# Expert outputs added into a table of token rows inside the loop, tokens gathered by a list, weights fetched by non-empty rank

### Which function is being tuned?

```python
xf = layer_norm(x)                                  # 625 x 512
h  = xf @ shared_w1 + shared_b1                     # shared expert, hidden 384 (gate and up interleaved)
z  = swiglu5(h, *shared_act) @ shared_w2 + shared_b2
w, idx = top_k(softmax(xf @ gate_w + gate_b), 2)    # 2 of 16 experts for each token
w  = w / w.sum(-1, keepdims=True)
for e in range(16):                                 # what einsum does over all experts
    oe[e] = swiglu5(xf @ expert_w1[e] + expert_b1[e], *expert_act[e]) @ expert_w2[e] + expert_b2[e]
y  = sum over the token's two experts of w * oe
return x + y + z
```

### What does the change do?

There is no table of slots for rows any more. A table of 3,200 entries of 8 bytes (token, weight) is filled by ten indirect transfers and read back as a list. Each block gathers its tokens with the list from `z_rows`, and its output, multiplied by its weights on VectorE (the bias rows on GpSimd), is added by an indirect transfer into `y_rows`, which starts as residual plus shared expert. These indirect transfers are issued by GpSimd; each accumulation waits for the one before. At the end two transfers copy `y_rows` to the output. Expert weights are fetched in the order of a list of the non-empty experts, made after the gate.

```diff
-        slot_in = nc.dram_tensor("slot_in", (BLOCKS * BLOCK, D), F32, kind="Internal").ap()
-        slot_out = nc.dram_tensor("slot_out", (BLOCKS * BLOCK, D), F32, kind="Internal").ap()
+        slot_of_token = nc.dram_tensor("slot_of_token", (BLOCKS * BLOCK, 2), F32, kind="Internal").ap()
+        z_rows = nc.dram_tensor("z_rows", (N + 128, D), F32, kind="Internal").ap()
+        y_rows = nc.dram_tensor("y_rows", (N + 128, D), F32, kind="Internal").ap()
...
 # SyncE
-            sp.wait_ge(vec_filled, RV.count(("x2", GNN, 3, T - 1)))
-            for e in range(ESLOTS):
-                load_expert(e, e)
+            for t in range(T):
+                sp.wait_ge(z_ready, z_count("yf", 0, t + 1))
+                sp.dma_start(z_rows[t * P:(t + 1) * P, :], Z[:, t, :]).then_inc(z_stored, 16)
             sp.wait_ge(routed, 1)
             first_rows(0)
-            sp.wait_ge(slots_filled, 16 * 2 * T)
-            for b in range(2):
-                sp.dma_start(XG[b], slot_in[b * BLOCK:(b + 1) * BLOCK, :]).then_inc(xg_loaded[b], 16)
+            sp.wait_ge(listed, 1)
+            for r in range(ESLOTS):
+                load_expert(expert_of(r), r)
+            sp.wait_ge(lists_filled, 16 * 2 * T)
+            sp.dma_start(LISTS[:, :, :], slot_of_token.rearrange("(b p) c -> p b c", p=BLOCK)).then_inc(lists_loaded, 16)
             sp.wait_ge(vec_filled, RV.count(("sh", T - 1, 0)))
             sp.wait_ge(vec_drained, RV.count(("sh", T - 1, 1)))
             first_rows(1)
+            expert_arrived(0)
+            sp.wait_ge(vec_drained, RV.count(("so", T - 1)))
+            sp.dma_start(y_rows[0:N, :].rearrange("(t p) d -> p t d", p=P), MX[:, :, :]).then_inc(y_begun, 16)
...
-            for e in range(ESLOTS, NE):
-                past = sp.value_load(PAST[0:1, e - ESLOTS:e - ESLOTS + 1], min_val=1, max_val=BLOCKS + 1)
-                sp.wait_ge(ew_loaded[e % ESLOTS], 32 * (e // ESLOTS))
+            for r in range(ESLOTS, NE):
+                e = expert_of(r)
+                past = sp.value_load(PAST[0:1, r - ESLOTS:r - ESLOTS + 1], min_val=1, max_val=BLOCKS + 1)
                 sp.wait_ge(o_filled, past)
-                load_expert(e, e % ESLOTS)
-            for t in range(T):
-                sp.wait_ge(y_ready, t + 1)
-                sp.dma_start(out.rearrange("(t p) d -> p t d", p=P)[:, t, :], MX[:, t, :]).then_inc(y_stored, 16)
-            sp.wait_ge(y_stored, 16 * T)
+                load_expert(e, r % ESLOTS)
+                if r > ESLOTS:
+                    expert_arrived(r - 1)
+            expert_arrived(NE - 1)
+            sp.wait_ge(added, 16 * BLOCKS)
+            sp.dma_start(out[0:HALF, :], y_rows[0:HALF, :]).then_inc(y_stored, 16)
+            sp.wait_ge(y_stored, 32)
...
 # GpSimd
-            for b in range(BLOCKS):
-                pool.dma_start(slot_in[b * BLOCK:(b + 1) * BLOCK, :], zero[:, 0:D]).then_inc(slots_zeroed, 16)
...
+            def gather_tokens(b):
+                if b >= 2:
+                    pool.wait_ge(xt_filled, b - 1)
+                pool.indirect_dma_start(out=XG[b % 2], out_offset=None, in_=z_rows[:, :],
+                                        in_offset=bass.IndirectOffsetOnAxis(ap=SLOT_TOKEN[b], axis=0)).then_inc(xg_loaded[b % 2], 16)
+            def scale_bias(b):
+                pool.wait_ge(row_loaded[b % 3], 48 * (b // 3 + 1))
+                nc.gpsimd.tensor_scalar(EB2[b % 3], EB2[b % 3], SLOT_WEIGHT[b], 1.0, ALU.mult, ALU.mult).then_inc(eb2_scaled, 1)
...
+            for b in range(BLOCKS):
+                if b + 2 < BLOCKS:
+                    gather_tokens(b + 2)
+                if b + 1 < BLOCKS:
+                    scale_bias(b + 1)
+                pool.wait_ge(o_drained, b + 1)
+                if b >= 1:
+                    pool.wait_ge(added, 16 * b)
+                pool.indirect_dma_start(out=y_rows[:, :], out_offset=bass.IndirectOffsetOnAxis(ap=SLOT_TOKEN[b], axis=0),
+                                        in_=OG[b % 2], in_offset=None, compute_op=ALU.add).then_inc(added, 16)
...
 # VectorE, in the loop
                     dve.wait_ge(o_filled, b + 1)
+                    dve.wait_ge(eb2_scaled, b)
                     if b >= 3:
-                        dve.wait_ge(stored[q], 16 * ((b - 1) // 2))
-                    V.tensor_tensor(OG[q], O_BANK[:, :], EB2[(b - 1) % 3], ALU.add).then_inc(o_drained, 1)
+                        dve.wait_ge(added, 16 * (b - 2))
+                    V.scalar_tensor_tensor(out=OG[q], in0=O_BANK[:, :], scalar=SLOT_WEIGHT[b - 1], in1=EB2[(b - 1) % 3],
+                                           op0=ALU.mult, op1=ALU.add).then_inc(o_drained, 1)
```

More of the change, by code:

```diff
@@ L179, in gps_layer @@
         neg1 = sb("neg1", [P, 1])
+        AUX = sb("AUX", [P, T, 2, 2])
+        LISTS = sb("LISTS", [128, BLOCKS, 2])
         WLOW = also("WLOW", [128, WSLOTS, KD, 512], "W")
@@ L240, in gps_layer @@
         consts_ready, zero_ready = sem("consts_ready"), sem("zero_ready")
-        table_zeroed, slots_zeroed = sem("table_zeroed"), sem("slots_zeroed")
+        table_zeroed, spares_zeroed = sem("table_zeroed"), sem("spares_zeroed")
         w_loaded = [sem(f"w_loaded{i}") for i in range(WSLOTS)]
@@ L321, in gps_layer @@
         BLKN = TR[:, 800:825].bitcast(I32)
-        LOADS = TR[:, 1440:1540].rearrange("p (b q) -> p b q", q=ESLOTS)
-        SLOTF4 = TR[:, 928:953]
         PAST = TR[:, 960:976].bitcast(I32)
-        GOT = ARENA[0:P, 0:T * 2 * D].rearrange("p (t c d) -> p t c d", t=T, c=2)
+        LISTE = TR[:, 976:992].bitcast(I32)
+        NZ, RKI, LISTF, RANKB = TR[:, 992:1008], TR[:, 1424:1440], TR[:, 1440:1456], TR[:, 1456:1481]
+        QUAD, PASTF, CMP2 = TR[:, 1488:1513], TR[:, 1520:1536], TR[:, 1536:1936]
+        SLOT_WEIGHT = [LISTS[:, b, 1:2] for b in range(BLOCKS)]
+        SLOT_TOKEN = [LISTS[:, b, 0:1].bitcast(U32) for b in range(BLOCKS)]
         PRM = sb("PRM", [NE + 1, 8])
@@ L331, in gps_layer @@
         ffn_w_loaded, gate_loaded, count_ready, tiles_ready = sem("ffn_w_loaded"), sem("gate_loaded"), sem("count_ready"), sem("tiles_ready")
-        logits_ready, gate_exp, picked_ready, routed, slots_filled = sem("logits_ready"), sem("gate_exp"), sem("picked_ready"), sem("routed"), sem("slots_filled")
+        logits_ready, gate_exp, picked_ready, routed, lists_filled = sem("logits_ready"), sem("gate_exp"), sem("picked_ready"), sem("routed"), sem("lists_filled")
+        lists_begun, lists_cleared, lists_loaded, slots_ready, listed = sem("lists_begun"), sem("lists_cleared"), sem("lists_loaded"), sem("slots_ready"), sem("listed")
+        z_stored, y_begun, added, eb2_scaled = sem("z_stored"), sem("y_begun"), sem("added"), sem("eb2_scaled")
         sgate_ready, ssig_ready, ste_ready = sem("sgate_ready"), sem("ssig_ready"), sem("ste_ready")
@@ L336, in gps_layer @@
         row_loaded, xg_loaded = [sem(f"row_loaded{s}") for s in range(3)], [sem(f"xg_loaded{s}") for s in range(2)]
-        stored = [sem(f"stored{s}") for s in range(2)]
         ew_ready = sem("ew_ready")
@@ L340, in gps_layer @@
         g_ready, u_ready, gu_ready, sig_ready, te_ready, tt_filled, tet_ready = sem("g_ready"), sem("u_ready"), sem("gu_ready"), sem("sig_ready"), sem("te_ready"), sem("tt_filled"), sem("tet_ready")
-        gathered = [sem(f"gathered{t}") for t in range(T)]
-        o_filled, o_drained, y_ready, y_stored = sem("o_filled"), sem("o_drained"), sem("y_ready"), sem("y_stored")
+        o_filled, o_drained, y_stored = sem("o_filled"), sem("o_drained"), sem("y_stored")
         XT_BANK, H_BANK, TT_BANK, O_BANK = [banks[0], banks[1]], [banks[2:4], banks[4:6]], banks[6], banks[7]
@@ L384, in moment_count @@
             return T * (n - 2) + tiles
+        HALF = 313
         SPLIT = 112
@@ L868, in _, with expert_of @@
                     sp.dma_start(SB1, A["L0_ffn_shared_b1"].partition_broadcast(P)).then_inc(ffn_w_loaded, 16)
+            def expert_of(r):
+                return sp.value_load(LISTE[0:1, r:r + 1], min_val=0, max_val=NE - 1)
             def load_expert(e, slot):
-                sp.dma_start(EW1[:, slot], A["L0_ffn_expert_w1"][e].rearrange("(k p) n -> p k n", p=128))\
+                sp.dma_start(EW1[:, slot], A["L0_ffn_expert_w1"][bass.ds(e, 1)].rearrange("o (k p) n -> p (o k) n", p=128))\
                     .then_inc(ew_loaded[slot], 16)
-                sp.dma_start(EW2[:, slot], A["L0_ffn_expert_w2"][e].rearrange("(k p) n -> p k n", p=128))\
+                sp.dma_start(EW2[:, slot], A["L0_ffn_expert_w2"][bass.ds(e, 1)].rearrange("o (k p) n -> p (o k) n", p=128))\
                     .then_inc(ew_loaded[slot], 16)
@@ L880, in first_rows, with expert_arrived @@
                 sp.dma_start(EACT[b].unsqueeze(1), act_table[bass.ds(e, 1)].partition_broadcast(128)).then_inc(row_loaded[b], 16)
-            sp.wait_ge(vec_filled, RV.count(("x2", GNN, 3, T - 1)))
-            for e in range(ESLOTS):
-                load_expert(e, e)
+            def expert_arrived(r):
```

(92 more changed lines are left out.)

### What does the profiler show before the change?

How to read it: one execution, slowest core, us unless ns; L and a number is a source line. 1 busy time by engine, 2 the same in 40 slices (tenths; PEclk the granted TensorE clock), 3 DMA queues, 4 the chain that set the end, 5 groups by cost and what they waited for, 6 DMA issues and landing times.

```text
span 1356.7 us, 15282 instructions
## 1 busy us (share of the span) xinstructions
PE 1173.8 (87%) x5625; PEld 867.7 (64%) x5625; DVE 770.0 (57%) x1439; ACT 471.0 (35%) x862; POOL 280.9 (21%) x221
## 2 busy tenths in 40 slices
PE   3998987999998989999937899899988898878991
PEld 2945567998864557998925677698875454434540
DVE  7456767666725756444539999564366343322442
ACT  2346535332344644442304555463211111111110
POOL 6004000002345554444412222100003000000003
PEclk9998998999998999999968899899979999888995
DMA  9954001112320111323370441223155367789434
GB/s 237 267 175 187 1 0 62 63 63 63 87 64 1 2 2 33 95 64 69 90 176 3 97 105 25 67 76 138 32 210 164 94 229 236 257 302 314 139 111 125
DMA packets 106920, 153.55 MB, mean 113 GB/s; under 512 B 51203, under 2 KB 51325, under 8 KB 106223
## 3 DMA queue, kind: packets, MB, share of 16 engines
q1 hardware_dynamic: 39294, 84.87, 17.7%
q0 software_dynamic: 49296, 39.51, 13.8%
q10 hardware_dynamic: 18258, 28.22, 6.7%
HBM read 122.55 MB, written 29.77 MB: 112 GB/s over the span
## 4 chain that ended last, share of the span: by engine, by line
PE 64%; DVE 19%; ACT 6%; DMA 5%; issue 4%; POOL 1%; ACTq 1%; SPq 0%; POOLq 0%; DVEq 0%
PE bank L451 16%; PE bank L706 12%; PE bank L783 8%; PE bank L516 4%; PE bank L440 4%; PE bank L800 4%; PE bank L522 2%; PE bank L540 2%; DVE YT L1578 2%; DMA EWS<-in_L_ffn_expert_w_dram 2%; PE bank L733 2%; DVE TRB L1447 2%; DVE YT L1553 1%; PE bank L563 1%; DMA W<-slot_in 1%
## 5 line engine op out<-in xcount | busy, mean ns | idle before, releaser
L947 POOL DMA_INDIRECT pair_table<-EA,idx x80 | 170.9, 2137 | 385.1 <-issue 198.2
L451 PE MATMUL bank<-YHIGH,WHIGH 128*128 128x314 f32 (+1 forms) x576 | 181.2, 315 | 12.4 <-DVE YLOW L1333 5.5
L451 PE MATMUL bank<-YHIGH,WLOW 128*128 128x314 f32 (+1 forms) x576 | 178.0, 309 | 0.0
L451 PE MATMUL bank<-YLOW,WHIGH 128*128 128x314 f32 (+1 forms) x576 | 177.9, 309 | 0.0
L783 PE MATMUL bank<-EWS,W 128*128 x400 | 137.8, 499 | 15.1 <-POOL zero L987 13.2
L783 PEld LDWEIGHTS bank<-EWS,W 128*128 128x128 f32 x400 | 77.7, 195 | 76.0 <-issue 31.5
L451 PEld LDWEIGHTS bank<-YHIGH,WHIGH 128*128 128x128 f32 x576 | 110.6, 192 | 16.8 <-issue 11.2
L451 PEld LDWEIGHTS bank<-YLOW,WHIGH 128*128 128x128 f32 x576 | 110.3, 191 | 0.2
L451 PEld LDWEIGHTS bank<-YHIGH,WLOW 128*128 128x128 f32 x576 | 110.2, 191 | 0.0
L1833 DVE TENSOR_TENSOR W<-bank,FREE 128x384 f32<-128x384 f32 x25 | 13.9, 558 | 160.9 <-issue 134.5
L706 PE MATMUL bank<-WHIGH,HTHIGH 128*125 128x512 f32 x240 | 96.2, 401 | 0.0
(11 more groups left out here) (300 smaller groups left out, 2211.0 us busy)
## 6 DMA issues: line engine op xcount, KB each, us to landing
EWS<-in_L_ffn_expert_w_dram SPq DMA_DIRECT2D x16, 1536.0 KB, 10.3
W<-in_L_mix_W_dram SPq DMA_DIRECT2D x16, 1024.0 KB, 5.2
EWS<-in_L_ffn_expert_w_dram SPq DMA_DIRECT2D x16, 768.0 KB, 12.2
pair_table<-zero POOLq DMA_DIRECT2D x5, 2441.4 KB, 43.7
ARENA<-pair_table POOLq DMA_DIRECT2D x5, 2441.4 KB, 14.8
FREE<-in_L_ffn_expert_b_dram ACTq DMA_DIRECT2D x23, 384.0 KB, 3.8
W<-in_L_gnn_W_dram SPq DMA_DIRECT2D x8, 1024.0 KB, 5.1
slot_in<-zero POOLq DMA_DIRECT2D x25, 256.0 KB, 4.4
```

The lines of the kernel that those rows point to most:

```text
L451: ins = pe.matmul(b[:, 0:n], Wp[:, w, k, m * 128:(m + 1) * 128], X[:, k, n0:n0 + n], start=(k == 0 and i == 0), stop=(k == KD - 1 and i == 2))
L947: pool.indirect_dma_start(out=pair_table[:, :], out_offset=bass.IndirectOffsetOnAxis(ap=idx[:, j:j + 1], axis=0), in_=VC[:, j, :], in_offs ...
```

### How fast was the old version?

| | |
|---|---|
| median of 3 runs | 1362.77 us (1361.36 to 1368.2) |
| profiled execution | 1358.4 us, its span 1356.7 us |
| busy share of the span | PE 87%, DVE 57%, ACT 35%, POOL 21% |
| DMA | 153.55 MB, mean 113 GB/s; highest slice of the page 314 GB/s |
| mean clock granted to TensorE | 0.941 |
| expert weights, page's part 6 | 16 transfers of 1536 KB, median 10.3 us to landing, and 16 of 768 KB, 12.2 us |

### What did the forecast say?

It took TensorE's 8.98 us per block to bound the expert loop, plus about 32 us of holes. Holes -20, tail -12, start +13, accumulations +4 made -15 us: 1348 us, 8 times in 10 between 1327 and 1372.

### Did it help?

The edit cost 4.3% of the run time.

The changed kernel takes 1425.64 us (median of 6 runs, 1417.82 to 1426.66), the kernel before 1366.41 us in its 6: a ratio of 1.0429 (95% interval 1.0399 to 1.0459). It is 4.3% slower. The profiled execution took 1426.09 us, its span is 1424.3 us against 1356.7 us.

| stretch | before | after | difference |
|---|---|---|---|
| start of the loop (first token transposes) | 1061.87 | 1075.29 | +13.4 |
| loop (from there to the last drained output) | 265.5 | 337.7 | +72.1 |
| tail (to the end of the span) | 29.3 | 11.4 | -17.9 |

What follows compares the result with a forecast made beforehand.

Steps and rivals of the forecast that it cites:

- 20 of the 32 us of holes go away, since each expert's weights come three blocks ahead: Expert loop: fetching weights by non-empty rank gives about three blocks (27 us) of lead, removing 20 of about 32 us.
- -20 + 4: Expert loop: 20 us of holes removed, 4 us added for accumulations slow under weight traffic.
- Accumulations under traffic, 4 us: Expert loop: accumulations run one after another, slow under weight traffic, and VectorE waits for them two blocks later; 4 us added.
- the way to a slower kernel through accumulations of 11 us each: Expert loop: accumulations longer than a block would set its period, 25 x 11 us, about 1377 us; chance of slower 0.17.
- The start 13 us later: Loop start: expert weights go out at about 1033, the list queues behind them; first tokens near 1075 instead of 1062.
- The tail 12 us shorter: After the last drain: one accumulation and an output copy replace 29 us of store, gathers, additions and output stores; 12 us off.
- 7 + 9 us: Tail: about 7 us for the last accumulating transfer, about 9 us for copying 1.28 MB inside HBM.
- the 1377 us named for the slower side: Whole kernel: time if accumulations of some 11 us each set the loop's period; chance of slower 0.17.

### Why was the prediction wrong?

The main cause of the 4.3% is the place of the token gathers in GpSimd's program. The gather of a block stands behind the accumulation of the block three earlier, and that accumulation waits until its output is drained; in the kernel before, the load of a block's rows stood behind the drain of the block four earlier. TensorE transposes the gathered tokens ahead of the output matmuls of the block two earlier, which the next accumulation needs. So gather, transposes, output, drain and accumulation form a ring that is walked once in each block, in 10.4 us without and 15 to 17 us with expert weights in flight, where a block without a hole took 8.98 us. With the gathers moved one block earlier, all else the same, the kernel took 1342.0 us instead of 1425.64, and TensorE's waits for gathered rows went from 94.4 us to the 15.5 us ahead of the first block.

TensorE's waits for loads in the loop of the kernel before, to which the first point comes back (us in total, times, longest; L987 is the instruction on GpSimd that passes the arrival of expert weights on):

```profile
PE bank L783 <- POOL zero L987: 13.2, 2, 9.5
PE bank L771 <- DMA W<-slot_in: 11.3, 4, 4.9
```

Point by point:

- **"20 of the 32 us of holes go away, since each expert's weights come three blocks ahead": the step that failed.** The weights did come in time: no wait for them is left in the chain, where transfers of 11.65 and 15.82 us stood before. But the sum took for granted that a block costs 8.98 us once they do, and asked of the new gathers only what they meet in traffic, not which instruction GpSimd must finish first. The loop grew by 72.1 us instead of shrinking by 16. With the order put right it takes 250.4 us, 15.1 less than before. That this is close to the forecast's -20 + 4 is in part luck. The 11.65 and 15.82 us are what the transfers took in the chain, not waits of TensorE. In the kernel before, TensorE waited 13.2 us in all for expert weights and 11.3 us for token rows. With the gathers one block earlier both are gone from the loop, and 13.3 us of waits for hidden values took their place; in one such hole VectorE took the hidden values 7.8 us after TensorE had them ready, just when the bias rows had landed.
- **Accumulations under traffic, 4 us, and the way to a slower kernel through accumulations of 11 us each: the wrong mechanism.** One landed 5.1 us after its issue in the median, and they never ran into each other: all 237.2 us that GpSimd waited ahead of them ended with the drain. With the gathers ahead, two of 25 waited for the one before, 10.2 us in all. What they cost is what they put ahead of a gather: with a plain write in their place the loop was 30.3 us shorter, 1.2 us in a block.
- **The start 13 us later: right in size, by two errors that cancel.** It was 13.4 us, 1061.87 to 1075.29. The forecast had the weights go out at 1033, 30 us for them and 12 us for the list of 3,200 pieces of 8 bytes, which is 1075. Measured, the weights went out from 1030.8, the list was issued at 1054.33 before they had all landed, and took 13.31 us, to 1067.64: 7 us ahead of the forecast. The gather of the first tokens, which the sum left out, then took 6.71 us.
- **The tail 12 us shorter: right in kind, too small.** It shrank by 17.9 us, 29.3 to 11.4. The last accumulation and the copy of the output were put at 7 + 9 us, which from 29.3 us leaves 13.3 off and not 12, and the 9 us came from no row; the copy was issued 4.8 us after the last drain, and 6.6 us later the span ended.
- **What the sum had no term for:** weight fetches and the clock make the ring longer. The output matmuls whose end releases the drain, and so the accumulation (at 1247.31 us in one round), also release the next fetch of weights (1246.41 us in the same), so that each of the 12 fetches met the gather behind it. With the fetches in the loop cut to 28% of their bytes, the kernel took 1373.46 us and its loop 283.3 instead of 337.7 us. In the next, after TensorE had waited 5.4 us, the output matmuls that the ring waits for took 4.31 us instead of 2.59; the granted clock was 0.84 in the mean of that stretch, against 1.00 in a quiet one. How the 54.4 us divide between landing and clock was not tried by itself.

The time of 1425.64 us lies above the range of 1327 to 1372 us and beyond even the 1377 us named for the slower side.

### What carries over to other kernels?

When a transfer moves to another engine's program, read what stands ahead of it there: an in-order engine turns the wait of one instruction into a wait of all behind it. Write down for each load which event releases it and how many blocks ahead of its use that is, before and after. Here the gather's buffer had been free for more than a round, and moving the call by one block, with no other edit, turned 4.3% slower into 1.6% faster.

A load whose release hangs on the output of the same pipeline closes a ring. Its period is the sum of everything on it, landing and issue times included, and no engine has to be full for it to bind: TensorE was busy 250 of the loop's 337.7 us. Count the lead in blocks. Here four blocks between a drained output and the load behind it gave a loop of 250.4 us, three gave 337.7 us.

### What did the runs show of the hardware that was not expected?

- An indirect transfer of 128 rows of 2 KB that adds in HBM takes GpSimd 1.74 us to issue, the same one that only writes 1.18 us. Median landing was 5.1 us against 3.4 us, and the share of the DMA engines that the queue of all of GpSimd's transfers took over the loop was 17.3% against 10.9%, for the same bytes (12.39 and 12.40 MB).
- An indirect gather of the same size had its rows in place in 3.7 to 4.2 us in the ten rounds of the chain without a fetch of weights, and in 7.0 to 8.9 us in the twelve in which a fetch of 2.36 MB was issued 2 to 3 us before it.
- A late gather cost more than the wait for it. In all twelve rounds with a landing of 7 us or more the four transposes behind it took 1.11 or 1.12 us, in the ten others 0.65 or 0.66 us; with the output matmuls at 4.31 instead of 2.59 us this made 2.2 us in the round from 1249.35 to 1265.60 us.
